# A recommendation tower: the first pair's one-hot columns made table by table, one more warm-up matmul, another order of steps

## The diff under test

VectorE makes the ones of the first pair in sixteen instructions of 512 columns, eight for table 0 (between the parts of its split, as before) and eight for table 1 after the split of table 1. TensorE's single steps of table 1 now wait each for its own ones. The count `dve_rows` follows. Before the first step nine warm-up matmuls run and not eight. `ORDER` is another string with the same letters: the first turning of a chunk now comes right after the sixteen single steps and not 22 steps in, and the products, turns and layers are interleaved in another way.

```diff
-ORDER = ("ooooooooooooooooooooocoocoooooooocooooooooooooooooocoooooocoooooc0ggg0ggggcgoooz0cgogofggggggcczc0cf"
-         "g0000ggggcggg001cc11c0zg2ggf1gg2gggz1111ff22f212212212")
+ORDER = ("oooooooooooooooocooooooooooooooooooooooocoocooooooooocooococoocc0gggoggggggcgzooogfooo00gggggoc0zccf"
+         "g0gggg0g0c0ggcz001fc111c1ggg1g2gg11gg112z2f2f2f2202212")
...
-WARM_UP = 8
+WARM_UP = 9
...
         def dve_rows(p):
 
-            return R + (R - 1) * (p - 1) if p else 0
+            return 2 * R + (R - 1) * (p - 1) if p else 0
...
+            def first_columns(i, j):
+
+                nc.vector.tensor_scalar(oh[:, j, B * i:B * i + B], tab_ids[:, 0, B * i:B * i + B], rowno[:, j:j + 1],
+                                        None, ALU.is_equal).then_inc(oh_ready, 1)
...
             for part in range(4):
                 for j in range(R // 4 * part, R // 4 * (part + 1)):
-                    onehot_columns(0, j)
+                    first_columns(0, j)
                 dve.wait_ge(th_ready, part + 1)
                 table_lo(0, 0, slice(R // 4 * part, R // 4 * (part + 1)))
             dve.wait_ge(th_ready, 5)
             table_lo(0, 1, slice(0, R))
+            for j in range(R):
+                first_columns(1, j)
...
                     pe.wait_ge(tl_ready, 5 if t else j // (R // 4) + 1)
-                    if t == 0:
-                        pe.wait_ge(oh_ready, j + 1)
+                    pe.wait_ge(oh_ready, R * t + j + 1)
```

## The program it belongs to

```python
e = jnp.stack([tbl_0[ids[:, 0]], ..., tbl_25[ids[:, 25]]], axis=1)
combined = jnp.concatenate([dense_features[:, None, :], sparse_features], axis=1)
interactions = jnp.einsum('bfd,bgd->bfg', combined, combined)
interactions_flat = interactions[:, _IU0, _IU1]
z = jnp.concatenate([dense_features, interactions_flat], axis=1)
h = jnp.concatenate([z, r_dense_features], axis=1)
h = jnp.maximum(h @ W_top1 + b_top1, 0.0)
h = jnp.maximum(h @ W_top2 + b_top2, 0.0)
y = h @ W_top3
```

## The kernel as it stood

| | before |
|---|---|
| time, median of 3 runs (lowest to highest) | 109.76 us (109.45 to 110.81) |
| profiled execution: its own time, its span | 110.81 us, 107.8 us |
| granted TensorE clock, mean | 0.984 |
| PE, PEld busy | 97.0 us (90%), 81.3 us |
| DVE, ACT, POOL busy | 60.5 us (56%), 51.0 us, 59.1 us |

### Its profile

One profiled execution on the slowest core, in us unless ns is written; L12 is line 12 of the kernel. 1 busy time (PEld: TensorE's weight loads), 2 busy tenths in 40 slices (PEclk: granted clock), 3 DMA queues, 4 the chain that ended last, 5 costly groups with the idle time before them and its releaser, 6 DMA issues.

```text
span 107.8 us, 3341 instructions
## 1 busy us (share of the span) xinstructions
PE 97.0 (90%) x1488; PEld 81.3 (75%) x1488; DVE 60.5 (56%) x92; ACT 51.0 (47%) x74; POOL 59.1 (55%) x63
## 2 busy tenths in 40 slices
PE   3948999999999999999996977789999997599992
PEld 3824788888888888889974866668788966499970
DVE  0199999999999999994000732470037502093120
ACT  4062539998688589583521324260321270123411
POOL 2178777777777878777767777777750000000000
PEclk9996699999999999999999999999999999999999
DMA  1999388899789983111111122111120000000000
GB/s 53 286 357 395 112 261 291 294 376 394 186 262 406 296 261 96 49 49 53 53 55 49 55 65 62 55 52 55 49 65 14 0 6 6 0 6 0 0 0 1
DMA packets 5826, 13.81 MB, mean 128 GB/s; under 512 B 1982, under 2 KB 1982, under 8 KB 5812
## 3 DMA queue, kind: packets, MB, share of 16 engines
q1 hardware_dynamic: 3876, 9.67, 25.8%
q0 software_dynamic: 1792, 3.67, 11.9%
q10 hardware_dynamic: 144, 0.26, 1.1%
HBM read 13.60 MB, written 0.00 MB: 126 GB/s over the span
## 4 chain that ended last, share of the span: by engine, by line
PE 83%; DVE 5%; issue 4%; DMA 4%; ACT 2%; DVEq 0%
PE sums L426 18%; PE sums L427 17%; PE prod L501 11%; PE sums L535 8%; PE flip L483 6%; PE sums L567 5%; DMA tab_ids<-onehot_ids 4%; PE sums L470 3%; PE sums L472 3%; DVE oh L357 3%; PE flip L554 2%; PE sums L516 2%; PE flip L567 2%; PE sums L579 2%; PE sums L528 2%
## 5 line engine op out<-in xcount | busy, mean ns | idle before, releaser
L259 POOL DMA_INDIRECT xg<-table,gids x56 | 58.3, 1041 | 20.1 <-issue 16.8
L426 PE MATMUL sums<-oh,th 128*128 128x512 f32 x80 | 32.8, 410 | 2.0 <-DVE tl L350 2.0
L357 DVE TENSOR_SCALAR oh<-tab_ids,rowno 128x1024 fp32r<-128x1024 int16 x43 | 29.8, 755 | 4.2 <-DMA tab_ids<-onehot_ids 4.2
L427 PE MATMUL sums<-oh,tl 128*128 128x512 f32 x80 | 32.0, 401 | 0.0
L426 PEld LDWEIGHTS sums<-oh,th 128*128 128x128 f32 x80 | 15.4, 192 | 6.8 <-DVE tl L350 3.7
L427 PEld LDWEIGHTS sums<-oh,tl 128*128 128x128 f32 x80 | 15.6, 195 | 3.0
L501 PE MATMUL prod<-xT 128*32 128x27 f32 x1024 | 13.7, 195 | 3.7 <-issue 2.8
L501 PEld LDWEIGHTS prod<-xT 128*32 128x32 f32 x1024 | 11.1, 109 | 6.1 <-issue 4.1
L350 DVE TENSOR_TENSOR tl<-tab,th 128x1024 fp32r<-128x1024 f32 (+1 forms) x15 | 14.5, 1001 | 0.3 <-ACT th L270 0.2
L315 ACT COPY xT<-flip 128x512 f32<-128x512 f32 (+1 forms) x16 | 9.4, 618 | 10.1 <-PE flip L483 10.0
L201 DVE COPY gram_sb<-prod 128x432 f32<-128x432 f32 x4 | 2.4, 608 | 18.4 <-PE prod L501 18.4
(11 more groups left out here) (54 smaller groups left out, 85.4 us busy)
## 6 DMA issues: line engine op xcount, KB each, us to landing
tab<-onehot_tables SPq DMA_DIRECT2D x11, 512.0 KB, 5.5
tab_ids<-onehot_ids SPq DMA_DIRECT2D x5, 256.0 KB, 5.8
xg<-table,gids POOLq DMA_INDIRECT x56, 3.3
w1z_sb<-w1z SPq DMA_DIRECT2D x1, 702.0 KB
tab<-onehot_tables SPq DMA_DIRECT2D x2, 256.0 KB, 4.6
w1d_sb<-w1d SPq DMA_DIRECT2D x1, 512.0 KB
w_sb<-w SPq DMA_DIRECT2D x1, 512.0 KB, 10.6
tab_ids<-onehot_ids ACTq DMA_DIRECT2D x1, 256.0 KB, 4.3
```

The source lines that it names most:

```text
L259: pool.indirect_dma_start(xg[:, q % XG_RING, s - lo, :], None, tables[s - 1], bass.IndirectOffsetOnAxis(ap=gids[:, n:n + 1], axis=0)).then ...
L357: nc.vector.tensor_scalar(oh[:, n % OH_RING, :], tab_ids[:, p % IDS_RING, :], rowno[:, j:j + 1], None, ALU.is_equal).then_inc(oh_ready, 1)
L426: nc.tensor.matmul(out_i, th[:, p % 2, i, j, :], one, start=(j == 0), stop=False)
L427: return nc.tensor.matmul(out_i, tl[:, p % 2, i, j, :], one, start=False, stop=(j == R - 1))
```

## A guess before measuring

The prediction took DVE to set the pace in the head and PE's own work to bound the kernel behind 17 us: 109.76 - 0.85 (head and turn) - 0.1 (order) = 108.8 us, range 107.4 to 109.9.

## On the chip

The kernel now needs 2.6% less time.

| | before | after |
|---|---|---|
| time, median of 12 runs each (lowest to highest) | 110.28 us (109.45 to 110.85) | 107.3 us (106.89 to 110.68) |
| ratio after / before, 95% interval | | 0.9736 [0.969, 0.9782] |
| profiled execution: its own time, its span | 110.81 us, 107.8 us | 108.23 us, 106.1 us |
| PE, DVE busy | 97.0, 60.5 us | 96.5, 61.3 us |

The change makes the kernel 2.6% faster, about 2.9 us. The ratios leave out executions more than 1.5% above the fastest of the same kernel (three of the twelve after, with a mean granted clock of 0.967 to 0.984, where the other nine have 0.999 to 1.000), so a ratio can differ from that of the medians.

A forecast was written before the change was run, and what follows sets the result against it.

The forecast's parts named there:

- both terms of the sum: Before the second pair starts, 0.85 us gained; behind 17 us, 0.1 us gained from the order, give or take 1 us.
- Halving the ones gains 0.4 us at the second pair, and a turn fills half of the wait: Second pair starts 0.4 us earlier with a chunk turn (0.44 us) already done in PE's wait: about 0.85 us gained.
- a part of table 0 comes every: In the head, one part of table 0 every 1.1 us in place of 1.67, table 0 ready near 9.8 us, not 11.8.
- the ones ready near 16.5 us: The second pair's first ones come behind DVE's other work, ready no earlier than before, so PE meets a wait there.
- Eight more instructions of VectorE: In making the first pair's ones, DVE's total of columns stays; eight more instructions cost a few hundredths of a us each.
- Behind 17 us the kernel is PE's own work; the order gains 0.1 us, give or take 1 us: After 17 us the order can win only waits, 2.8 us of "issue" in the products and smaller ones; 0.1 us taken.
- The clock costs little there: Between 6.9 and 12.3 us the clock's drop to 0.70 costs little, as DVE sets the pace in that stretch.

## Review

### Why the prediction was wrong

The forecast was 108.8 us (107.4 to 109.9), no change over 2%; it is 107.3 us, ratio 0.9736 [0.969, 0.9782]. The direction was right, the size a third (0.95 us forecast, 2.9 us measured), and both terms of the sum were wrong: 0.85 us ahead of 17 us, where nothing clear of the noise was gained, and 0.1 us behind, where all of it was. That the direction came out right is in the main luck. (The sum also started from 109.76 us, the median of three runs; the twelve of the result have 110.28.)

**The main cause is the order of the steps: it takes stalls of PE away.** With the new order and everything else as in the kernel after, but the first pair's ones made 1024 columns at a time as before, the ratio is 0.969 [0.9613, 0.9768]; the whole change gave 0.9733 [0.9679, 0.9787] on the same chip. With the new ones and nine warm-ups under the old order nothing is gained: 1.0166 [1.0093, 1.0239], from three executions, of which the one with the clock up took 111.06 us, as the kernel before there. The warm-up alone gave 1.0039 [0.9995, 1.0083].

**"Halving the ones gains 0.4 us at the second pair, and a turn fills half of the wait": the halving gained nothing.** The mechanism ahead of 17 us was read rightly: a part of table 0 comes every 1.13 us (1.1 forecast), the first pair ends at 15.2 us (15 forecast), the second pair's ones are what is waited for, and the gain stays in a wait. But the prediction put the ones ready near 16.5 us, and they were ready only near 17.1. PE started the second pair at 17.31 us with the turn done, against 16.90 us without it. Two terms were mis-sized. Eight more instructions of VectorE were to cost a few hundredths each; back to back two narrow ones take 0.79 us where a wide one takes 0.67, so each of the eight costs 0.12 us, 1.0 us in all. The Trainium skill says in "VectorE: DVE Perf Modes", section "The TRN2 errata", that operations from SBUF pay a fixed cost per instruction; the trace agrees, with 481 ns for 512 columns and 758 ns for 1024 (means of the kernel after). And the second pair's tables came early in the trace on which the forecast rested: ScalarE began to split them at 11.96 us there, and at 12.40 to 12.86 us in the other four profiles with wide ones, in which VectorE waited 0.7 to 1.3 us for them. All in all VectorE began the second pair's ones at 15.31 to 16.23 us in the five profiles with wide ones, and at 15.95 to 16.78 us in the six with narrow ones: no earlier. What can pay is the turn of the first chunk in front of the second pair: it stands where PE waited 0.4 to 0.6 us for ones in two profiles with wide ones and the old order ahead of the tail. What this is worth was not timed by itself.

**"Behind 17 us the kernel is PE's own work; the order gains 0.1 us, give or take 1 us": this is the step that failed.** PE's waits behind 17 us in the old order were 5.05 us: 3.5 us of "issue", 0.96 us for ScalarE's copy of a turn, 0.6 us others. In the kernel after they are 2.97 us without the wait for the second pair's ones, and 1.76 us in a second profile of the same kernel. In the profiled pair two stalls in the products of the last tile, 1.77 us, are gone and 0.8 us of the waits for the copy; ahead of the tail "issue" is 2.2 us against 1.7, but only 0.97 us in the second profile. With only the last 41 letters of the order put back the kernel kept 0.9787 [0.9723, 0.9851]; with only these letters new it had 0.9917 [0.9871, 0.9963]. So of the 2.6 to 3.1% some 2 points lie ahead of those letters, and the share of the letters is 0.5 to 0.8 points. Of the two stalls in the last tile's products only the one of 1.12 us goes with these letters: the one of 0.65 us stayed when they alone were new, and was gone in each of the seven profiles with the new order ahead of them.

**Why an order can take "issue" away.** The prediction left these stalls as something that cannot be read. They can: PE runs out of instructions. The profile before has eleven transfers of 16 KB on the instruction queue, for some 2,980 matmuls and weight loads. In all eleven profiles of this case every stall of "issue" of 0.6 us or more, 27 of them, stands at one of six places in PE's stream that are a multiple of 256 instructions apart, whatever step stands there, and ends 2.2 to 2.9 us behind the start of such a transfer. Short products (27 columns) go by at 11 ns, each with a weight load of its own, so a stretch of them is through its 256 instructions before the next are there; the longer matmuls (0.12 to 0.13 us each for the layers' of 128 columns and for those of 256, 0.23 us for 512) give the transfer its time. Where the 1.12 us stall was, one such block held 2.33 us of work before and took 3.45 us; with layers among the products it held 4.12 us and took no longer than that. With the last eight pieces of the products put in a row, the other steps as they were, the block held 1.31 us of work and ended in a stall of 2.60 us, where there had been none; its transfer started 2.3 to 2.6 us ahead of the stall's end. The Trainium skill, "Runtime: NRT & Kernel Launch", section "Instruction fetch mechanics", says that instructions are refilled in 16 KiB blocks of 256 over a DMA queue of the sequencer's own, and the trace agrees. It also says that the cost of crossing a block is "mostly hidden"; here it was not: 3.5 us of 107.8 before, and the measurement decides.

What was not shown is what sets the start of a transfer. For the block in front of which the stall of 1.12 us stood, it started 0.8 to 1.4 us behind PE's entry into the block before, in all eleven profiles. For the block in front of which the stall of 0.65 us stood, it started 4.0 to 5.2 us behind PE's entry into the block before in the four profiles with the old order ahead of the last 41 letters, and at most 1.0 us behind it in the seven with the new one. This fits that the same last letters meet a stall there behind the old order and none behind the new; the reason for the late start is open. So is why two profiles of one and the same kernel have 2.2 and 0.97 us of "issue" in all. A shift of the stream against its blocks was tried only in passing: a ninth warm-up under the old order left the four stalls at the same places, at 0.91 to 1.38 us instead of 0.65 to 1.12.

**"The clock costs little there": right.** The granted clock was 0.70 from 6.9 to 12.3 us before and 1.00 after. In the profile of the kernel before with nine warm-ups it stayed at 1.00 there too, and PE started the second pair at 16.86 us, against 16.90 us.

### What to carry to other kernels

Where PE runs hundreds of short matmuls, look at its "issue" waits beside the times of the instruction queue's transfers: if each wait ends nearly the same time behind a transfer (here 2.2 to 2.9 us), mix the short matmuls with long ones that are due anyway. Before an engine's work is cut finer so that its reader can start earlier, look for what the reader meets next; here 1.7 us won became a wait of 1.5 us. And take the time at which a transfer lands from more than one trace, if there is more than one.

### What the runs showed of the hardware

The instructions of TensorE arrive in blocks of 16 KB, which are 256 recorded instructions here; the transfer of one takes 0.9 to 1.6 us. Where PE stood waiting for a block (27 stalls of 0.62 to 2.60 us in eleven profiles), it went on 2.2 to 2.9 us behind the start of the transfer.

After a long stall in the products near 57 us the granted clock fell, in three profiles, to the lower of its two levels (1.2 instead of 2.4 GHz) for part of the next few microseconds. With wide ones the stall was 1.83 us, and PE, back at work, had this window from 60 to 64 us:

```profile
60.00:64.00 4.00, 4.00 (x65) 3.68 (x53) 1.87 (x4) 0.86 (x2) 2.92 (x4) 0.57 0.21 54
```

The profiles with stalls of 1.38 and 2.19 us there had it too (0.57 and 0.66 from 60 to 64 us); those with 0.65 to 1.30 us did not, nor did the one with 2.60 us at 92 us. That the stall brings it on is not shown. Matmuls of 256 columns follow each other there every 0.22 us, not 0.12.
